# One-hot tiles of the slot finding moved from GpSimd to DVE

## The edit

GpSimd makes no one-hot tile; DVE makes all 32, each in one operation of 128 x 4224, in turn in the two buffers that it had. `dve_turn` and `hot_of` follow from that. The other two buffers stay allocated.

```diff
         TURN_AT = (7, 8, 9, 10)
         CENTRE_AT = 2
+        POOL_TILES = 0
...
         def on_pool(T):
 
-            return T % 4 == 3
+            return T % 4 == 3 and T < POOL_TILES
 
         def dve_turn(T):
 
-            return 3 * (T // 4) + T % 4
+            return sum(1 for U in range(T) if not on_pool(U))
 
         def hot_of(T):
```

## What the kernel has to compute

```python
h = relu(layernorm(x))                       # layer 0: additive attention, 8 heads of 64
x = x + L0(h, adj, W, a_origin, a_dst)       # softmax over the neighbours of each node
h = relu(layernorm(x))                       # layer 1: q, k, v projections, 8 heads of 64
q, k, v = h @ Wqs, h @ Wks, h @ Wvs          # per head
scores = q @ k.T * 64 ** -0.5 + 0.01 * eye - 1e16 * (1 - max(adj, eye))
x = x + (softmax(scores) @ v) @ Wo
```

## The kernel as it stood

| | before |
|---|---|
| time, median of 3 | 2041.98 us |
| time of the profiled execution | 2038.59 us |
| its span in the profile | 2036.3 us |
| PE busy | 1906.7 us (94%) |
| DVE busy | 1402.9 us (69%) |
| ACT busy | 1115.9 us (55%) |
| POOL busy | 721.6 us (35%) |
| mean granted PE clock | 0.974 |

### One profiled run, no edit

How to read it: one execution, slowest core, us unless ns; L and a number is a source line. 1 busy time by engine, 2 the same in 40 slices (tenths; PEclk the granted TensorE clock), 3 DMA queues, 4 the chain that set the end, 5 groups by cost and what they waited for, 6 DMA issues and landing times. The chain is left out here.

```text
span 2036.3 us, 79662 instructions
## 1 busy us (share of the span) xinstructions
PE 1906.7 (94%) x30479; PEld 1523.0 (75%) x30479; DVE 1402.9 (69%) x3305; ACT 1115.9 (55%) x1631; POOL 721.6 (35%) x748
## 2 busy tenths in 40 slices
PE   6979999999999898988959999999999999999995
PEld 3548888888888544544548888888888888888884
DVE  7564445544444668878537888888888888888884
ACT  4653222222223332322147788778778778878873
POOL 1000000000000009999954444444444444444440
PEclk9998999999999899989969999999999999999998
DMA  5115444444444633322288899999999999989991
GB/s 191 45 41 193 155 154 157 169 173 169 155 154 130 160 131 102 100 84 74 84 288 289 302 320 307 302 320 322 299 310 323 306 307 322 311 298 321 319 294 42
DMA packets 166189, 434.19 MB, mean 213 GB/s; under 512 B 63075, under 2 KB 67172, under 8 KB 162022
## 3 DMA queue, kind: packets, MB, share of 16 engines
q0 software_dynamic: 64512, 266.10, 37.9%
q1 hardware_dynamic: 93126, 103.19, 16.0%
q10 hardware_dynamic: 8480, 63.97, 8.8%
HBM read 389.02 MB, written 44.18 MB: 213 GB/s over the span
## 5 line engine op out<-in xcount | busy, mean ns | idle before, releaser
L1836 POOL DMA_INDIRECT gt_kv<-key_value_rows,all_key_at x448 | 448.4, 1001 | 511.9 <-PE gt_psO L1937 503.2
L669 PE MATMUL ga_psO<-l_emx,ga_colsT 128*128 128x260 f16 x4096 | 485.0, 274 | 0.0
L1969 ACT ACTIVATE gt_kT<-gt_psK 128x1024 f16<-128x1024 f16 x448 | 458.7, 1024 | 19.6 <-PE gt_psK L1884 18.8
L669 PEld LDWEIGHTS ga_psO<-l_emx,ga_colsT 128*128 128x128 bf16 x4096 | 390.1, 97 | 54.0
L1976 ACT ACTIVATE gt_e<-gt_psS 128x512 f32<-128x512 f32 x544 | 325.3, 598 | 183.9 <-PE gt_psS L1917 155.1
L1917 PEld LDWEIGHTS gt_psS<-gt_q,gt_kT 128*128 128x128 f16 x8704 | 329.2, 98 | 68.6 <-issue 1.1
L2070 DVE TENSOR_TENSOR gt_weight<-gt_e,gt_weight 128x512 f16<-128x512 f32 x544 | 373.7, 687 | 3.8
L1917 PE MATMUL gt_psS<-gt_q,gt_kT 128*128 128x64 f16 x8704 | 344.1, 193 | 0.0
L692 ACT ACTIVATE ga_colsT<-ga_psT 128x768 bf16<-128x768 f32 x192 | 141.6, 739 | 369.5 <-PE ga_psT L652 320.5
L1936 PE MATMUL gt_psO<-gt_kv,gt_weight 128*128 128x65 f16 x4352 | 335.8, 193 | 6.2 <-issue 4.5
L1937 PE MATMUL gt_psO<-gt_kv,gt_weight 128*128 128x64 f16 x4352 | 336.4, 193 | 0.0
(11 more groups left out here) (194 smaller groups left out, 1996.8 us busy)
## 6 DMA issues: line engine op xcount, KB each, us to landing
pre_big<-in_adj ACTq DMA_DIRECT2D x30, 2048.0 KB
key_value_rows<-pj_row SPq DMA_DIRECT2D x32, 516.0 KB, 2.8
gt_q<-query_tiles SPq DMA_DIRECT2D x128, 128.0 KB
ga_xt<-in_x SPq DMA_DIRECT2D x32, 256.0 KB
x<-ga_x SPq DMA_DIRECT2D x32, 256.0 KB
pre_big<-x SPq DMA_DIRECT2D x8, 1024.0 KB, 5.5
query_tiles<-pj_query SPq DMA_DIRECT2D x64, 128.0 KB, 2.5
gt_xt<-x SPq DMA_DIRECT2D x32, 256.0 KB
```

Of the source, the lines that this page charges most:

```text
L669: mm = nc.tensor.matmul(psO[:, k, b, 0:sh.GC], colsT[:, k, j * P:(j + 1) * P], emx[:, j, q, b * sh.GC:(b + 1) * sh.GC], start=j == 0 and q ...
L1836: nc.gpsimd.indirect_dma_start(out=kv[:, j, :], out_offset=None, in_=rowD, in_offset=bass.IndirectOffsetOnAxis(ap=key_at[:, T, j:j + 1], a ...
L1969: nc.scalar.activation(kT[:, j % KEYS, :], psK[:, key_bank(j), :], ACT.Copy).then_inc(keys_ready, 1)
```

## A guess before measuring

The prediction took GpSimd to set the end of the 760 to 1025 us stage, where PE should be the bound. Savings of 23.5 + 4 - 5 - 2.5 = 20 us take 2042 to 2022 us, range 2015 to 2034 us.

## On the chip

The kernel now needs 1.0% less time.

| | before | after |
|---|---|---|
| time, median of 3 | 2041.98 us (2041.70 to 2043.12) | 2021.05 us (2019.42 to 2023.66) |
| time of the profiled execution | 2038.59 us | 2023.66 us |
| its span | 2036.3 us | 2021.4 us |
| from the copy of the slots to the first gather | 267.06 us | 248.02 us |
| DVE busy in the whole span | 1402.9 us | 1432.7 us |

The ratio is 0.9899, with a 95% interval from 0.9884 to 0.9913: 1.0% faster, 17.8 to 23.7 us. The fourth row is the length of the stage that the change touches, read from the two traces: it begins where DVE copies the slots (759.67 us before, 761.27 us after) and ends where GpSimd issues the first gather (1026.73 and 1009.29 us). It is 19.0 us shorter.

A forecast was written before the change was run, and what follows sets the result against it.

The forecast's parts named there:

- The prediction's claim that GpSimd, and not PE, set the end of the stage: Between 760 and 1025 us, GpSimd, busy 263.1 of 264.5 us, sets the end; PE waits for it 23.5 us.
- the whole 4 us: PE's granted clock falls where it waited for GpSimd; removing those waits was estimated to save another 4 us.
- The step on the end of the stage: At the stage's end, the last stores must land in place of the wait for GpSimd, costing 2 to 3 us.
- 5 us of new waits of PE for DVE: In the stage, DVE's 233.7 us nearly equal PE's 234.5 us of work, so unevenness not hidden costs PE 5 us.
- The way to the other side: One-hot tiles ahead of evictions put all 36.6 us on PE's path, against 27.5 gained: about 2051 us; slower given 0.06.
- the four PSUM buffers: In the stage, they let PE run about four outputs ahead, hiding most of DVE's unevenness; 5 us of waits remain.

## Afterwards

### Why the prediction held

The main cause of the 20.9 us that the change saved: PE no longer waits for the one-hot tiles of GpSimd, 23.5 us in five waits, which made GpSimd the bound of this stage although it made only a quarter of the tiles. (The stage is counted from the copy of the slots to the first gather; it went from 267.06 to 248.02 us.) The runs that bear on it: with half of GpSimd's work put back beside the changed kernel, but read by nobody, the kernel took 2022.7 us; with GpSimd making every eighth tile, so seldom that PE never waits, 2019.8 us; both beside 2040.5 us for the kernel before on the same chip. What GpSimd does costs little, as far as half of its work shows (2.8 us of the stage at most); waiting for it did the harm.

The prediction's claim that GpSimd, and not PE, set the end of the stage was right. Its tile took 33 us, though its median operation takes 0.60 us and there are 33 of them (20 us), because it stands still while DVE makes a tile: 264 x 0.596 + 24 x 4.6 = 268 us, against 263 us measured.

The stage's sum, PE's work + PE's idle time + what follows PE's last matmul. The last three columns are the runs in which PE never waits for GpSimd either: four of its tiles made but unread, DVE's added tiles cut to a 33rd part, and every eighth tile made by GpSimd.

| us | before | after | difference | forecast | unread | cut | eighth |
|---|---|---|---|---|---|---|---|
| waits for GpSimd | 23.55 | 0 | -23.55 | -23.5 | 0 | 0 | 0 |
| PE's own work (same 2048 matmuls) | 235.30 | 231.12 | -4.2 | -4 | 233.93 | 232.67 | 232.70 |
| waits for DVE (chunks of the input) | 0.18 | 6.69 | +6.5 | +5 | 6.34 | 3.98 | 4.83 |
| the first wait, for DVE's picks | 6.04 | 5.21 | -0.8 | 0 | 6.04 | 5.21 | 6.04 |
| PE's last matmul to the first gather | 2.00 | 4.99 | +3.0 | +2.5 | 4.50 | 4.70 | 4.20 |
| stage | 267.06 | 248.02 | -19.0 | -20 | 250.81 | 246.56 | 247.77 |

The first wait is 6.04 us in the three traces in which GpSimd makes tiles, and 5.21 us in the two in which it makes none.

The second row is the clock. In the trace before, this is PE after its 7.86 us wait, and in the trace after, after one of 2.15 us (start, us, instruction, idle time before):

```profile
968.88 0.20 PE L1454 MATMUL pj_psI<-pre_big,pj_hot 128*128 128x14 f16 x1 [7.86 <-POOL pj_hot L1419]
...
969.82 4.01 PE L152 MATMUL pj_psP<-pre_big,pj_hT 128*128 128x512 f16 x12
```

```profile
886.46 2.76 PE L152 MATMUL pj_psP<-pj_hT,pre_big 128*128 128x512 f16 x12 [2.15 <-DVE pj_hT L1570]
```

Twelve such matmuls take 4.01 and 2.76 us. The mean granted clock of 960 to 980 us rises from 0.83 of full speed, so that part of the stretch ran at the lower of the two levels, to 1.00 after. Behind the other two long waits for GpSimd inside the stage, of 4.32 and 5.03 us, the next twelve took 3.69 and 4.60 us: with the 4.01 these are 4.1 us over three times 2.75, nearly all of the 4.2 us.

That the whole 4 us came back was in part luck. The prediction gave the 4 us as an estimate without its working, and in the trace after no wait for DVE cost any clock. In the three other runs without waits for GpSimd some did: with the added tiles cut, twelve matmuls behind a wait of 2.15 us took 4.45 in place of 2.76 us, and with every eighth tile by GpSimd, 24 matmuls behind one of 2.17 us took 7.04 in place of 5.35 us. There PE's own work was 232.7 to 233.9 us, 1.4 to 2.6 us less than before.

```profile
926.31 7.04 PE L152 MATMUL pj_psP<-pj_hT,pre_big 128*128 128x512 f16 x24 [2.17 <-DVE pj_hT L1570]
```

The step on the end of the stage was right too: where PE's last product waited 5.5 us for GpSimd, the stage now ends on the stores of the last rows. The chain of the end after, DVE's last reading of slots, the next stage's first operation and the first gather:

```profile
1004.42 0.15 DVE L1682 COPY all_own_at<-pj_psI 128x5 f32<-128x5 f32 x1
1008.54 0.72 DVE L2030 TENSOR_SCALAR gt_own<-all_slot_one,all_own_at 128x64 f16<-128x64 f16 x4 [3.97 <-PEq L105]
1009.29 1.30 POOL L1837 DMA_INDIRECT gt_kv<-key_value_rows,all_key_at  x1 [326.17 <-POOLq L105]
```

DVE is idle for 4.0 us before the next stage, where it was 1.0 us before. The last store is issued at 1004.2 us and such a store lands 2.9 us later in the median, which fits; that no other thing holds the barrier was not tried.

One step was nearly right in its sum and wrong in its reason: 5 us of new waits of PE for DVE were counted because the eight added tiles bring DVE to nearly the same time as PE. The waits came to 6.7 us, but with the added tiles cut to a 33rd part 4.0 us of them stayed. Most of them belong to tiles that DVE had always made, which stand in its order ahead of the chunks that PE needs next; they appear once PE no longer waits for GpSimd. The 34 us of added work on DVE account for 2.7 us of waits. With it cut the stage was 1.5 us shorter, as PE's own work took 1.6 us more in that run.

The way to the other side, all of DVE's added 36.6 us on PE's path and about 2051 us, is ruled out by the trace after: PE's waits for DVE in the stage are 6.7 us in all, beside the first wait of 5.2 us, which was there before. DVE was busy 198 of 265 us in the stage before, so it had the room. The prediction's reason, that the four PSUM buffers let PE run ahead of DVE, is not shown: no run changed their number.

### What to carry to other kernels

An engine that makes a small share of a product can still bound a stage: divide its busy time by its tiles, and compare that with the pace at which the reader wants them, not with its share of the work. When the waits for it are taken away, look for the waits that they hid (here 4.0 us), for they take back part of the gain. Work that moves to an engine with idle time costs what its order makes others wait for (here 2.7 us of waits for 34 us of work), not its duration. A gain in clock read from one profile is worth a second one: here it was 4.2 us in one and 1.4 to 2.6 us in three others.

### What the runs showed of the hardware

GpSimd's operation (0.596 us in the median) and DVE's one-hot operation, which reads two tiles of SBUF, hardly run together: in the time of each of DVE's 24 tiles at most one operation of GpSimd started, those that met a tile lasted up to 5.19 us, and in the run with GpSimd's tiles unread (up to 6.78 us) 132 of them took 177.4 us, against 178.8 us for their own time plus that of DVE's 22 tiles. DVE pays far less. In the stage, DVE's picks (two SBUF inputs) and its eviction of queries (one input from PSUM), before and then after:

```profile
L1657 DVE SCALAR_TENSOR_TENSOR pre_big<-pj_column,pj_key_code 128x264 f16<-128x264 f16 x56 | 24.0, 475 | 0.0
L1694 DVE SCALAR_TENSOR_TENSOR pj_query<-pj_psP,pj_query 128x512 f16<-128x512 f32 x24 | 16.4, 685 | 26.9 <-ACT pj_query L1532 26.8
```

```profile
L1658 DVE SCALAR_TENSOR_TENSOR pre_big<-pj_column,pj_key_code 128x264 f16<-128x264 f16 x56 | 21.0, 423 | 0.0
L1695 DVE SCALAR_TENSOR_TENSOR pj_query<-pj_psP,pj_query 128x512 f16<-128x512 f32 x24 | 16.4, 684 | 10.0 <-ACT pj_query L1533 9.8
```

The picks fall from 475 to 423 ns without GpSimd, the evictions stay at 685 and 684 ns. With GpSimd at work again, its tiles unread, the picks took 464 ns. The Trainium skill, "SBUF — State Buffer", section "Who interferes with whom", states that a DVE instruction with two SBUF inputs contends with a GpSimd instruction that reads SBUF, that one with at most one, outside the modes that use two ports, does not, and that the ports they share are an exclusive lock. The trace agrees on the first two, and on the lock for GpSimd. For DVE it does not show that the lock holds it up for as long: its longest tile beside GpSimd took 4.75 us against 4.56 us without, 0.19 us more. That tile, at 962.45 us, began with 0.57 us of an operation of GpSimd still to run; the one at 867.56 us began with 0.35 us still to run and took 4.54 us, no longer than without GpSimd. DVE's idle time ahead of its tiles is 1.2 us in all in both traces, and that is a wait for PE, so no delay stands there either.
